# Taking the roots of two score units in one ScalarE operation

### Which function is being tuned?

```python
scores = jnp.einsum('bhtd,bhsd->bhts', q, k) * scale
alibi = -jnp.abs(rel).astype(jnp.float32) * alibi_slopes[None, :, None, None]
scores = jnp.where(causal[None, None], NEG, scores + alibi)
num = 0.5 * (1.0 + scores * jax.lax.rsqrt(1.0 + scores * scores))
probs = num / (jnp.sum(num, axis=-1, keepdims=True) + eps)
out = jnp.einsum('bhts,bhsd->bhtd', probs, v)
```

### Which lines change?

Instead of one root per unit, one operation covers two adjacent units, 1024 columns, and raises the semaphore by 2 when it ends. It waits until both units are squared. The last pair of item 1 keeps two operations of 512 columns. There are 11 wide operations and 2 narrow ones where there were 24. Squares, products and the order strings stay as they are.

```diff
                 yield
-                for u in units:
-                    act.wait_ge(*squared(i, u + 1))
-                    act.activation(ratio[i][:, u % RING, :], ratio[i][:, u % RING, :], ACT.Abs_reciprocal_sqrt,
-                                   bias=1.0).then_inc(rooted.of(i), 1)
+                wide = 1 if i == B - 1 and burst == NU // 2 - 1 else 2
+                for u in units[::wide]:
+                    act.wait_ge(*squared(i, u + wide))
+                    both = ratio[i][:, u % RING:u % RING + wide, :].rearrange("p u c -> p (u c)")
+                    act.activation(both, both, ACT.Abs_reciprocal_sqrt, bias=1.0).then_inc(rooted.of(i), wide)
```

### Where does the old version spend its time?

The page is one execution under the profiler, slowest core; times in us unless marked ns, Lnnn a source line. Parts: engine busy times, 40 slices in busy tenths (PEclk is TensorE's granted clock), DMA queues, the critical chain, the costliest instruction groups (busy, mean ns, idle before and its releaser), DMA issues.

```text
span 217.2 us, 4448 instructions; the slowest of 8 cores (214.5 to 217.2 us)
## 1 busy us (share of the span) xinstructions
PE 188.3 (87%) x1688; PEld 153.2 (71%) x1697; DVE 145.6 (67%) x444; ACT 109.2 (50%) x251; POOL 67.6 (31%) x91
## 2 busy tenths in 40 slices
PE   7985895799759999999999999999997896898664
PEld 5863763476435679999998999999995555464542
DVE  3237589958883678865457784758356688778763
ACT  2024652488029553326342334444879388996152
POOL 8810799514247300316220010000002621443011
PEclk9998599999997999999999999999999699999885
DMA  5999311101510500002000000000000000000001
GB/s 129 279 311 340 128 48 48 53 0 52 144 50 6 142 0 5 0 0 77 23 0 3 0 3 2 2 3 0 3 0 0 3 0 0 3 0 5 2 0 48
DMA packets 4853, 10.37 MB, mean 48 GB/s; under 512 B 608, under 2 KB 2016, under 8 KB 4704
## 3 DMA queue, kind: packets, MB, share of 16 engines
q1 hardware_dynamic: 4832, 10.09, 15.9%
HBM read 9.82 MB, written 0.26 MB: 46 GB/s over the span
## 4 chain that ended last, share of the span: by engine, by line
PE 61%; DVE 19%; ACT 7%; DMA 4%; issue 3%; SPq 2%; POOL 1%; another core or an unknown queue 0%; POOLq 0%; DVEq 0%; ACTq 0%
PE bank L951 13%; PE bank L928 8%; PE bank L929 7%; PE bank L930 7%; DVE negmax L1265 4%; PE bank L690 4%; DMA x_in<-in_L_attn_x 4%; PE bank L818 3%; DVE probs L1418 2%; PE bank L767 2%; PE bank L771 2%; PE bank L710 2%; PE bank L835 1%; ACT w_down L596 1%; POOL probs L444 1%
## 5 line engine op out<-in xcount | busy, mean ns | idle before, releaser
L641 ACT ACTIVATE silu_g<-bank 128x256 f32<-128x256 f32 x64 | 24.4, 386 | 41.5 <-PE bank L930 40.4
L1372 DVE TENSOR_TENSOR hidden<-silu_g,bank 128x256 f32<-128x256 f32 x64 | 26.0, 418 | 20.7 <-ACT silu_g L641 20.5
L928 PE MATMUL bank<-tt_hi,gu_hi 128*128 128x256 f32 x128 | 39.5, 308 | 0.5 <-DVE hidden L1372 0.4
L929 PE MATMUL bank<-tt_lo,gu_hi 128*128 128x256 f32 x128 | 35.8, 279 | 0.0
L930 PE MATMUL bank<-tt_hi,gu_lo 128*128 128x256 f32 x128 | 35.7, 279 | 0.0
L951 PE MATMUL bank<-w_down,hidden 128*128 128x128 f32 x256 | 34.4, 276 | 0.1
L951 PEld LDWEIGHTS bank<-w_down,hidden 128*128 128x128 f32 x256 | 31.4, 191 | 0.8 <-issue 0.5
L444 POOL TENSOR_SCALAR_AFFINE_SELECT probs<-probs 128x256 f32<-128x256 f32 (+1 forms) x24 | 13.1, 553 | 57.5 <-DVE probs L1418 57.5
L497 POOL TENSOR_TENSOR gu_lo<-ratio,gu_hi 128x512 fp32r<-128x512 f32 x16 | 20.2, 1277 | 24.6 <-ACT gu_hi L648 24.4
L928 PEld LDWEIGHTS bank<-tt_hi,gu_hi 128*128 128x128 f32 x128 | 24.2, 189 | 1.8 <-issue 1.0
L929 PEld LDWEIGHTS bank<-tt_lo,gu_hi 128*128 128x128 f32 x128 | 24.2, 189 | 0.2
(11 more groups left out here) (248 smaller groups left out, 392.9 us busy)
## 6 DMA issues: line engine op xcount, KB each, us to landing
ratio<-in_gu SPq DMA_DIRECT2D x16, 256.0 KB, 2.9
w_down<-in_L_ffn_down_proj SPq DMA_DIRECT2D x1, 2048.0 KB, 16.4
probs<-in_wd SPq DMA_DIRECT2D x3, 512.0 KB, 5.7
late<-in_late SPq DMA_DIRECT2D x1, 679.5 KB, 9.9
ratio<-in_wmod_b SPq DMA_DIRECT2D x1, 640.0 KB, 12.1
x_in<-in_L_attn_x SPq DMA_DIRECT2D x2, 128.0 KB, 6.8
out<-x_a SPq DMA_DIRECT2D x2, 128.0 KB, 1.8
ratio<-in_wmod_a SPq DMA_DIRECT2D x1, 128.0 KB, 5.3
```

The lines of the kernel that those rows point to most:

```text
L641: act.activation(silu_g[:, c % 2, :], GU[i][c % len(GU[i])][:, 0:T], ACT.Silu).then_inc(silu_done.of(i), 1)
L928: pe.matmul(dst, gu_hi[:, n, c, :], tt_hi[i][:, :], start=True, stop=False, skip_group_check=True)
L929: pe.matmul(dst, gu_hi[:, n, c, :], tt_lo[i][:, :], start=False, stop=False, skip_group_check=True)
L1372: dve.tensor_tensor(hidden[:, (i * NCH + c) % HIDDEN, :], silu_g[:, c % 2, :], GU[i][c % len(GU[i])][:, T:2 * T], ALU.mult).then_inc(hidde ...
```

### How fast was the old version?

| | us |
|---|---|
| median of 3 runs | 220.06 (219.89 to 222.53) |
| profiled execution | 218.92 |
| its span, slowest core (6) | 217.2 |
| spans of the 8 cores | 214.5 to 217.2 |
| PE busy | 188.3 (87%) |
| DVE (VectorE) busy | 145.6 (67%) |
| ACT (ScalarE) busy | 109.2 (50%) |
| POOL (GpSimd) busy | 67.6 (31%) |

### What did the forecast say?

The prediction took ScalarE and a loop through root, VectorE product and TensorE score to share the limit. Item 1's 1.7 us and item 0's 0.2 us summed to +1.9 us, giving 221.9 us, 8 times in 10 between 220.2 and 223.4.

### Did it help?

| | before | after |
|---|---|---|
| median of 4 runs, us | 219.97 (219.30 to 222.53) | 223.07 (222.70 to 223.63) |
| profiled execution, us | 218.92 | 223.63 |
| its span, slowest core, us | 217.2 | 221.9 |

The account below looks back on a forecast made before the run.

Parts of the forecast that it names:

- the direction: Whole kernel: slower, by +1.9 us; chance of faster by over 2% 0.01, within 2% 0.94, slower by over 2% 0.05.
- the late signal: Wide pairs: the first unit's product can start only when the whole wide root has ended, about 0.43 us later.
- one term, item 1: Item 1's five wide pairs: at most 2.15 us lost; four taken at full price, 1.7 us.
- That ScalarE would save 1.0 us: ScalarE's roots: 0.09 us less for each of 11 wide operations, 1.0 us in all.
- That the first product would start about 0.43 us later and each wide pair pass it on, less what other work absorbs: Item 1's loop: each wide pair holds back the next by about 0.43 us, less whatever idle or other work absorbs.
- That item 0 would cost 0.2 us: Item 0's pairs: they run while VectorE is mostly busy with other work, so 0.2 us is counted.
- That products might catch up, so that only ScalarE's occupancy counts and the time falls to 219.1 us: Rival: products catch up during the squares, the late start costs nothing, the 1.0 us saved shows in full: 219.1 us.

### Why the kernel became slower, and where the forecast was right

The kernel went from 219.97 to 223.07 us, a ratio of 1.0146 (1.0107 to 1.0186). The forecast was 221.9 us in a range of 220.2 to 223.4: the direction and the late signal were right, and one term, item 1, was too small, because one wait of the wide root was put at nothing.

**The main cause.** A root over two units tells VectorE of the first unit only when both are done. In item 1 VectorE's product of that first unit lies in a loop: root, product, the next score on TensorE (which needs the bank that the product reads), square, root. That loop already set the step before: its four legs, 0.65, 0.75, 0.43 and 0.49 us, make up the whole distance of 2.32 us between two root pairs. The product started 1.09 us behind the start of the roots instead of 0.65. With narrow roots as before and only the signal of the first unit held back to the end of the second, item 1's steps from one root pair to the next went from 2.33 to 2.84 us, its stretch from 12.06 to 14.20 us, and the kernel was slower by a ratio of 1.0105 (1.0036 to 1.0173). With the change item 1 lost 2.72 us. Held back in this way the product starts 1.18 us behind the roots, 0.09 us later than with a wide root, so an estimate of the late signal's share in the change is 2.14 - 5 x 0.09, about 1.7 us. The other 1.0 us is the wait of the wide root for the second square, below. With both waits put on narrow roots item 1 lost 2.87 us, so the two explain the loss without any wide operation.

**That ScalarE would save 1.0 us** (11 times 0.09, from 1.14 us for two roots and about 1.05 for a wide one): right as a busy time, 12.5 instead of 13.5 us of roots, the wide one 1.05 to 1.06 us. Hardly any of it came off the end: set against narrow roots with the same two waits, the width was worth 0.15 us in item 1. ScalarE idled 0.44 to 0.72 us before the second square of each pair, so its own work was not what limited item 1. The Trainium skill, in "Perfetto Trace Analysis", section "Optimizing Scalar/DVE Operations", says that grouping can improve throughput if the engine is saturated, and that where it isn't and makes other engines wait, "breaking up instructions may allow work to be completed sooner". By its busy share ScalarE was nearly full here (4.67 us of 5.00 from 185 to 190 us, before), so the first sentence alone would have pointed to a gain. The second fits what the traces show: before, ScalarE idled at most 0.28 us before these squares, and joining the roots opened up to 0.72 us.

**That the first product would start about 0.43 us later and each wide pair pass it on, less what other work absorbs:** right. It measured 0.44 us. The forecast took four of five pairs at full price, 1.7 us, which is what the estimate above gives for the late signal; with the signal alone held back the steps grew by 0.52, 0.48, 0.52, 0.17 and 0.46 us.

**That item 1 would lose 1.7 us, four pairs at 0.43:** this term was mis-sized; it lost 2.72. The 1.7 us priced the late signal alone. A second wait was put at nothing, which costs about 1.0 us: 0.21 once and, as an estimate from the starts below, 0.20 in each of four steps.
- The wide root has to wait for the end of the second square, where the first narrow root overlapped it. Its start went from 0.49 us behind the start of that square to 0.69. With narrow roots and this wait alone the steps grew from 2.33 to 2.47 us, and item 1 by 0.49 us in all. Together with the late signal's 0.44 us a full step grew by 0.62 us, not 0.43. In "ScalarE: Activation LUTs", section "What ACT_TABLE_LOAD costs", the Trainium skill says that back-to-back ACTIVATEs overlap by about 93 ns. The trace here shows 0.11 us for a square of 0.60 us whose root begins 0.49 us behind its start, and the overlap is lost once the root waits for that square.
- All five wide pairs cost something, by both waits together. The steps grew by 0.62, 0.59, 0.63, 0.28 and 0.38 us. The fourth grew least because other work had already stretched it to 2.67 us; the last is followed by a narrow pair, which pays no wait for the second square.
- The first root of item 1 starts 0.21 us later, once.

**That item 0 would cost 0.2 us:** right in size, 0.26 us up to item 1's first square on the cores at the shorter level. The forecast reasoned that VectorE has other work there; 0.14 us of it is there at the first product of layer 1, which starts 1.09 us behind the first root instead of 0.95, and how the rest built up was not followed. With wide roots in item 0 alone the kernel's ratio was 1.0025 (0.9990 to 1.0060); with wide roots in item 1 alone it was 1.0148 (1.0090 to 1.0206), the same as with both.

**That products might catch up, so that only ScalarE's occupancy counts and the time falls to 219.1 us:** they don't, and the time was 223.07 us. The next score needs the first product and not the last one, and TensorE stood waiting for it for 1.04 us in the pair read in detail.

**Not a cost of the wide operation itself.** With both waits put in by hand and every root of item 1 512 columns wide, the steps were 2.99 us against 2.95 with wide roots, and the kernel took 223.62 us against 220.90 of the kernel before beside it, in one run of each. The width gave 0.03 to 0.04 us back in each of the first four steps, and 0.09 in the fifth.

### What carries over to other kernels?

Joining two operations saves one fixed cost (0.08 us here) and holds the first half's result back by the length of the second (0.44 us here); so look first for a loop that the first half closes through other engines, not at how busy its engine is. Such a loop can be priced from the timeline step by step, and then every wait that the joined operation needs has to be priced too, its wait for the end of the operation just before it on the same engine included. To learn which half of a merge costs, keep the narrow operations and give them the merged one's waits and signals, one at a time.

### What did the runs show of the hardware beyond that?

- A root that waits by semaphore for the square just before it on ScalarE loses the overlap with it: it started 0.63 us behind the start of a 0.60 us square instead of 0.49, though this narrow root reads the result of the square before that one. The wide root started 0.69 us behind it, 0.06 us later than the narrow root with the same wait; why was not followed.
- The steps of item 1 agree within 0.02 us over all 8 cores, but other stretches have two levels. From the start of item 1's last root pair to the end it is 18.1 to 18.4 us on seven cores before and 19.36 on one; after, it is 18.2 on three cores and 19.1 to 19.4 on five. They differ in TensorE's clock, which is 2.4 GHz at a granted share of 1.00 and 1.2 GHz at 0.50, and mixed between. In windows of 2 us counted from the last root pair, every core with the long tail fell to 0.50 or 0.53 somewhere from 6 to 10 us behind it, and every core with the short tail was at 1.00 there (before, after, item 1 alone, only the late signal, and both waits: 40 cores). Stretches of after in that tail, of cores 1 (the longer level, last root pair at 202.78) and 4 (the shorter, at 200.60); the columns are the length, the busy us of PE, PEld, DVE, ACT and POOL, the granted clock, and DMA:

```profile
core 1: us, PE busy (x) PEld busy (x) DVE busy (x) ACT busy (x) POOL busy (x), PEclk, DMA share, GB/s
207.00:211.00 4.00, 2.67 (x16) 2.35 (x17) 3.18 (x17) 0.80 (x5) 0.22 (x1) 0.85 0.00 0
211.00:215.00 4.00, 3.30 (x16) 2.80 (x14) 2.37 (x11) 1.46 (x4) 0.71 (x2) 0.73 0.00 0
```

```profile
core 4: us, PE busy (x) PEld busy (x) DVE busy (x) ACT busy (x) POOL busy (x), PEclk, DMA share, GB/s
207.00:211.00 4.00, 3.18 (x18) 2.39 (x18) 2.74 (x13) 1.39 (x8) 0.93 (x2) 1.00 0.00 0
211.00:215.00 4.00, 2.12 (x10) 1.55 (x10) 3.06 (x16) 3.04 (x12) 0.93 (x2) 0.81 0.00 0
```

  This is no part of the cause as far as the runs go: with both waits on narrow roots, where item 1 took longest, all 8 cores had the short tail (18.1 to 18.2 us), and with wide roots in item 1 alone six of eight. Why some cores lose the clock there was not followed.
- The start of layer 1's first root lies between 163.7 and 168.8 us over the cores of these kernels, though nothing ahead of it was changed. The time of the slowest core therefore scatters by more than some of these effects, and the small ones, the 0.26 us ahead of item 1 and the 0.49 us of the wait for both squares, are seen only within the traces.
